# The bias of the values in the expert stage: added by VectorE as it empties PSUM, not by matmuls with a row of ones

## The chip, the cores and the metric

One core of one Trainium2 chip runs the whole kernel. The metric is the time of the device in microseconds, the median of three runs. One more execution was profiled; its rows give the time of every instruction on TensorE (PE; its weight loads are PEld), VectorE (DVE), ScalarE (ACT), GpSimd (POOL) and the DMA queue of SyncE (SP).

## What is computed

Two layers, each with an attention-like part and a feed-forward part, on 2 x 2048 tokens of 256 features. The change concerns the seam between the mixture of experts of the first layer and the attention of the second. Cut to that:

```
# first layer, second half: 8 experts, the token's best two are weighed in
for e in range(E):
    g = xf @ gate_proj[e].T
    u = xf @ up_proj[e].T
    o = silu(g) * u @ down_proj[e].T
    y = y + combine_w[:, None] * o
# second layer, attention: its input x is the normalized sum
vx = x @ wv_w.T + wv_b          # the values; wv_b is the bias of this case
...
o = einsum('bhts,bhsd->bhtd', softmax(att), vx)
```

## The kernel before

The kernel is five stages in a row (`phase_a` with `phase_t`, `phase_d`, `phase_m`, `phase_e`, `phase_f`), each a block in which every engine has its own written-out queue of instructions; semaphores order them, and a barrier stands between stages. Only `phase_m` is touched.

`phase_m` takes the 4096 tokens in NG = 8 groups of 512 (GT = 4 tiles of 128). For a group g it runs 8 experts; k = 8g + e counts them. TensorE's queue holds for each k `gate_up(k)` (8 records of 512 columns) and then `down(k-1)` (8 records of 256 columns). ScalarE applies SiLU to the gate, VectorE multiplies (`hidden`, L1007) and later adds the weighted result to X (`combine`, four pieces). Between the experts of group g stands the side work of its neighbours: the normalization, turn and routing of group g+1 (`turn2`, `choose`, VectorE's `scores`, `choice`, `shares`), and for group g-1 the operands of the next stage: `turn3` at e = 3, `queries` at e = 4, `values` at e = 5. All of these use the one PSUM tile psT; psV is a view of it. For the last group there is no further group beside it, so its side work stands alone at the end of the stage (the tail).

`values(g)` multiplies the turned tokens xoT with wv into psV, and closes each of its four tiles with a matmul of `ones` (one row of 128 ones) and `vbias` (one row of 256), which adds the bias. ScalarE's `keep_v(g)`, at e = 6, copies psV to the SBUF tile vst, whose layout is head, tile, 32 columns of which 16 are used. It waits for the values and, from the second group on, until the stores of the group before have landed (`d_stored`). GpSimd and ScalarE meanwhile split the queries and the tokens into three bf16 parts: `round_high` (ACT), a rest (POOL, L1067), `round_mid` (ACT), the last part (POOL, L1070). In ScalarE's queue of the tail `keep_v(7)` stands between `round_high(7, 1)` and `round_mid(7, 0)`. SP stores both parts and vst once `v_kept` and `low_done` say so, and the stage ends when these have landed.

TensorE waits with `turn2(g)` until `v_kept` says that the values of group g-3 are out of psT. `down(k)` waits for `hidden(k)` and, for its first two tiles, for the first half of `combine(k-1)`; `gate_up(k)` waits for `hidden(k-2)`. TensorE waits for wv, wa and the bias (`o_loaded`, L1237) ahead of `gate_up(0)`.

Of the kernel before, what the change touches and what calls it, by code (L numbers as in the profile page):

```python
# [5 lines left out]
P = 128  # L6
ALU = mybir.AluOpType
ACT = mybir.ActivationFunctionType
# [6 lines left out]
B, L, D, H = 2, 2048, 256, 16  # L15
d = D // H
# [3 lines left out]
KC = D // P  # L20
GT = 4
NG = NT // GT
# [36 lines left out]
def rstd(dve, ch, mv, ve, ti, tj, t, rs, nm):  # L59

    ch.link(dve.tensor_scalar(ve, mv[:, :, 1], EPS, None, ALU.add))
    ch.link(dve.tensor_scalar(ti, ve.bitcast(I32), 1, None, ALU.arith_shift_right))
    ch.link(dve.tensor_scalar(tj, ti, -1.0, MAGIC, ALU.mult, ALU.add))
    r = tj.bitcast(F32)
    for step in range(3):
        ch.link(dve.tensor_tensor(t, r, r, ALU.mult))  # L67
        ch.link(dve.scalar_tensor_tensor(t, t, -0.5, ve, ALU.mult, ALU.mult))
        ch.link(dve.scalar_tensor_tensor(rs, t, 1.5, r, ALU.add, ALU.mult))  # L69
        r = rs  # L70
    return dve.scalar_tensor_tensor(nm, mv[:, :, 0], -1.0, rs, ALU.mult, ALU.mult)
# [811 lines left out]
def phase_m(nc, T, W, xp, qp, vx):  # L883

    X, ident, mv2 = T["X"], T["ident"], T["mv2"]
    with ExitStack() as c:
        sb = lambda n, s, dt=F32: c.enter_context(nc.sbuf_tensor("m_" + n, s, dt))
# [12 lines left out]
        ceq = sb("ceq", [P, GT, NE, NE]); cgt = sb("cgt", [P, GT, NE, NE]); rank = sb("rank", [P, GT, NE])  # L900
        wsum = sb("wsum", [P, GT]); wt = [sb(f"wt{i}", [P, GT, NE]) for i in range(2)]
        sg = sb("sg", [P, 2, GTOK]); hh = sb("hh", [P, 2, GTOK])
        wv = sb("wv", [P, KC, D]); wa = sb("wa", [P, KC, P]); vbias = sb("vbias", [1, D]); ones = sb("ones", [1, P])
        part = sb("part", [P, 2, 3, KC, GTOK], BF16); rest = sb("rest", [P, 2, KC, GTOK]); qf = sb("qf", [P, KC, GTOK])
        vst = sb("vst", [P, H, GT, 32])
        psT = ps("psT", [P, KC, GTOK]); psG = [ps(f"psG{i}", [P, GTOK]) for i in range(2)]; psU = [ps(f"psU{i}", [P, GTOK]) for i in range(2)]
        psY = ps("psY", [P, GT, D])
        psV = psT[:].rearrange("p k (j c) -> p (k j) c", c=D)
# [10 lines left out]
        D_SHARE = 16 * 7  # L919
# [5 lines left out]
        @block.sync  # L925
        def _(sp):
            def store_operands(g):
                sp.wait_ge(v_kept, g + 1)
                sp.wait_ge(low_done, g + 1)
                b, t0 = g // (NG // B), g % (NG // B) * GTOK  # L930
                for a, dst in enumerate((xp, qp)):
                    for m in range(3):
                        sp.dma_start(dst[m, b].rearrange("(k p) t -> p k t", p=P)[:, :, t0:t0 + GTOK], part[:, a, m]).then_inc(d_stored, 16)
                sp.dma_start(vx[b * H:(b + 1) * H, :, t0 // P:t0 // P + GT].rearrange("h p k e -> p h (k e)"),
                             vst[:].rearrange("p h k e -> p h (k e)")).then_inc(d_stored, 16)

            sp.dma_start(gbias[:], W["bias"].to_broadcast([P, NE])).then_inc(p_loaded, 16)
            sp.dma_start(low[:].rearrange("p i j -> p (i j)"), W["low"].to_broadcast([P, NE * NE])).then_inc(p_loaded, 16)
            sp.dma_start(gw[:], W["gwT"].rearrange("(k p) e -> p k e", p=P)).then_inc(w_loaded, 16)
            for k in range(KC):  # L940
                sp.dma_start(wg[:, k], W["wgT"][k * P:(k + 1) * P]).then_inc(w_loaded, 16)
                sp.dma_start(wu[:, k], W["wuT"][k * P:(k + 1) * P]).then_inc(w_loaded, 16)
            sp.dma_start(wd[:], W["wdT"]).then_inc(w_loaded, 16)
            sp.dma_start(wv[:], W["wvT"].rearrange("(k p) n -> p k n", p=P)).then_inc(o_loaded, 16)
            sp.dma_start(wa[:], W["wa"].rearrange("(k p) n -> p k n", p=P)).then_inc(o_loaded, 16)
            sp.dma_start(vbias[:], W["wv_b"]).then_inc(o_loaded, 16)
            for g in range(NG):
                store_operands(g)
            sp.wait_ge(d_stored, NG * D_SHARE)

        @block.vector
        def _(dve):
            v = nc.vector
            ch = Chain(dve, chain)
# [42 lines left out]
            def shares(g):  # L997
                ch.link(v.tensor_tensor(sel[:], sel[:], sco[:], ALU.mult))
                ch.link(v.tensor_reduce(wsum[:], sel[:], AX.X, ALU.add))
                ch.link(v.tensor_scalar(wsum[:], wsum[:], 1e-20, None, ALU.add))  # L1000
                ch.link(v.reciprocal(wsum[:], wsum[:]))
                v.tensor_tensor(wt[g % 2][:], sel[:], wsum[:].unsqueeze(2).to_broadcast([P, GT, NE]), ALU.mult).then_inc(weights, 1)

            def hidden(k):
                dve.wait_ge(silu_done, k + 1)
                dve.wait_ge(gu_done, k + 1)
                v.tensor_tensor(hh[:, k % 2], psU[k % 2][:], sg[:, k % 2], ALU.mult).then_inc(h_done, 1)  # L1007

            def combine(k):

                g, e = k // NE, k % NE
                if e == 0:
                    dve.wait_ge(weights, g + 1)
                dve.wait_ge(down_done, k + 1)
                dve.wait_ge(y_used, GT * k)
                for j in range(GT):
                    xs = X[:, GT * g + j]
                    v.scalar_tensor_tensor(xs, psY[:, j], wt[g % 2][:, j, e:e + 1], xs, ALU.mult, ALU.add).then_inc(y_used, 1)  # L1018

            rstd(v, ch, mv2[:], ve2[:], ti2[:], tj2[:], tt2[:], rs2[:], nm2[:]).then_inc(stats2, 1)  # L1020
            ch.link(v.memset(ones[:], 1.0))
            dve.sem_inc(staged, 1)
            dve.wait_ge(p_loaded, 32)
            scores(0)
            choice()
# [1 line left out]
            for k in range(NG * NE + 1):  # L1027
                g, e = k // NE, k % NE
                if k < NG * NE:
                    hidden(k)  # L1030
                if k >= 1:
                    combine(k - 1)
                if e == 0 and g >= 1:
                    dve.wait_ge(y_used, GT * k)
                    moments(g - 1)
                if e == 4 and g + 1 < NG:
                    scores(g + 1)
                if e == 5 and g + 1 < NG:
                    choice()
                if e == 6 and g + 1 < NG:  # L1040
                    shares(g + 1)

        @block.gpsimd
        def _(pool):
# [33 lines left out]
        def _(act):  # L1078
            a = nc.scalar
# [34 lines left out]
                act.wait_ge(q_done, g + 1)  # L1114
                a.activation(qf[:], psT[:], ACT.Copy).then_inc(q_kept, 1)

            def keep_v(g):
                act.wait_ge(v_done, g + 1)
                if g >= 1:
                    act.wait_ge(d_stored, g * D_SHARE)  # L1120
                a.activation(vst[:, :, :, 0:d].rearrange("p h t e -> p t h e"), psV.rearrange("p j (h e) -> p j h e", h=H), ACT.Copy).then_inc(v_kept, 1)

            def round_high(g, i):
                if i == 0:
                    act.wait_ge(turned3_kept, g + 1)
# [8 lines left out]
                a.activation(part[:, i, 1], rest[:, i], ACT.Copy).then_inc(mid, 1)  # L1134

            normalize2(0)
            act.wait_ge(staged, 2)
            keep2(0)
            exps(0)
            for g in range(NG + 1):  # L1140
                for e in range(NE):
                    k = g * NE + e
                    if g < NG:
                        act.wait_ge(g_done, k + 1)
                        if k >= 2:
                            act.wait_ge(h_done, k - 1)
                        a.activation(sg[:, k % 2], psG[k % 2][:], ACT.Silu).then_inc(silu_done, 1)  # L1147
                    more, past = g + 1 < NG, g >= 1
                    if e == 0 and more:
                        normalize2(g + 1)  # L1150
                    if e == 1 and g >= 2:
                        round_mid(g - 2, 1)
                    if e == 2 and more:
                        keep2(g + 1)
                    if e == 3 and more:
                        exps(g + 1)
                    if e == 3 and past:
                        normalize3(g - 1)
                    if e == 4 and past:
                        keep3(g - 1)  # L1160
                        round_high(g - 1, 0)
                    if e == 5 and past:
                        keep_q(g - 1)
                        round_high(g - 1, 1)
                    if e == 6 and past:
                        keep_v(g - 1)
                    if e == 7 and past:
                        round_mid(g - 1, 0)
            round_mid(NG - 1, 1)
# [2 lines left out]
        def _(pe):  # L1172
            t = nc.tensor
# [52 lines left out]
            def values(g):  # L1226
                pe.wait_ge(q_kept, g + 1)
                for j in range(GT):
                    for k in range(KC):
                        t.matmul(psV[:, j], xoT[:, k, j * P:(j + 1) * P], wv[:, k], start=(k == 0), stop=False)  # L1230
                    last = t.matmul(psV[:, j], ones[:], vbias[:], start=False, stop=True)
                last.then_inc(v_done, 1)

            pe.wait_ge(w_loaded, 96)
# [4 lines left out]
            for g in range(NG + 1):  # L1239
                for e in range(NE):  # L1240
                    k = g * NE + e
# [616 lines left out]
```

## Time and profile before

| | us |
|---|---|
| median of 3 runs (2907.66 to 2918.67) | 2913.27 |
| the profiled execution | 2921.22 |
| its span, first to last instruction | 2919.1 |
| TensorE busy in the span | 2487.4 (85%) |
| VectorE busy | 2016.9 (69%) |
| ScalarE busy | 1447.0 (50%) |
| GpSimd busy | 317.6 (11%) |
| `phase_m`, from the barrier to the first load of `phase_e` | 611.7 to 1096.1 |

### The profile page before, as it was taken

How to read it: one execution, taken by the hardware profiler on the slowest of the kernel's cores; microseconds unless marked ns; L12 is line 12 of the kernel's file. 1: busy time of each engine (PE TensorE's matmuls, PEld its weight loads, DVE VectorE, ACT ScalarE, POOL GpSimd, SP SyncE). 2: the span in 40 equal slices, each digit the busy share in tenths (PEclk: the TensorE clock that was granted, in tenths of full speed). 3: DMA queues.
4: the chain of work that ended last, by engine and by line, in shares of the span. 5: the costliest groups of instructions: out<-in, count | busy, mean ns of one | idle time of the engine just before them, and what ended most of it. 6: DMA issues, size and time to landing. Idle time of an engine off the chain costs nothing. (4 is left out here: it accounts for less than half of the span.)

```text
span 2919.1 us, 51009 instructions
## 1 busy us (share of the span) xinstructions
PE 2487.4 (85%) x17586; PEld 1160.2 (40%) x17736; DVE 2016.9 (69%) x3774; ACT 1447.0 (50%) x1827; POOL 317.6 (11%) x652
## 2 busy tenths in 40 slices
PE   4604689849999967999999999999999999996787
PEld 3403567625655531333232332323323323323666
DVE  6477333335545529899898998989989989953455
ACT  4401233322343320666666666666666666674443
POOL 2400134421211220000000000000000000002000
PEclk9755797869999985999999999999999999998999
DMA  3343554310211221100101010100101010100000
GB/s 130 123 126 79 150 157 125 103 57 1 66 43 36 72 70 44 47 20 26 31 16 31 16 30 17 30 25 22 30 16 30 16 31 16 30 5 6 15 22 22
DMA packets 127953, 140.70 MB, mean 48 GB/s; under 512 B 27489, under 2 KB 103522, under 8 KB 127074
## 3 DMA queue, kind: packets, MB, share of 16 engines
q1 hardware_dynamic: 127714, 137.43, 16.6%
q8 instruction: 160, 2.62, 0.4%
q14 instruction: 79, 0.65, 0.1%
HBM read 82.43 MB, written 54.53 MB: 47 GB/s over the span
## 5 line engine op out<-in xcount | busy, mean ns | idle before, releaser
L1384 DVE TENSOR_REDUCE e_mx<-e_psM 128x1 f32<-128x512 f32 x2048 | 1315.5, 686 | 136.3 <-PE e_psM L1496 129.6
L1471 ACT ACTIVATE e_Pt<-e_psS 128x1024 f32<-128x1024 f32 x1024 | 993.0, 1021 | 530.9 <-PE e_psS L1505 527.6
L1496 PE MATMUL e_psM<-e_XS,e_QS 96*128 96x512 bf16 x2048 | 725.7, 394 | 35.1 <-DMA e_XS<-xp 25.4
L1505 PE MATMUL e_psS<-e_QS,e_XS 128*128 128x512 bf16 x1898 | 581.2, 382 | 25.3 <-issue 15.3
L1516 PE MATMUL e_psO<-e_Pt,e_Vh 128*32 128x512 f32 x4096 | 547.1, 606 | 0.7 <-ACT e_Pt L1471 0.7
L1496 PEld LDWEIGHTS e_psM<-e_XS,e_QS 96*128 96x128 bf16 x2048 | 198.3, 97 | 675.0 <-DVE e_mx L1384 471.2
L1505 PEld LDWEIGHTS e_psS<-e_QS,e_XS 128*128 128x128 bf16 x2048 | 197.9, 99 | 218.8 <-ACT e_Pt L1471 28.3
L1147 ACT ACTIVATE m_sg<-m_psG 128x512 f32<-128x512 f32 x64 | 38.2, 597 | 278.5 <-PE m_psG L1203 278.5
L1516 PEld LDWEIGHTS e_psO<-e_Pt,e_Vh 128*32 128x32 f32 x4096 | 80.8, 108 | 216.0 <-issue 214.4
L1446 POOL TENSOR_TENSOR e_M<-e_mneg,e_one 128x16 bf16<-128x16 f32 x32 | 7.1, 221 | 1452.9 <-DVE e_mneg L1389 1452.9
L1007 DVE TENSOR_TENSOR m_hh<-m_psU,m_sg 128x512 f32<-128x512 f32 x64 | 44.2, 691 | 146.4 <-PE m_psU L1203 146.3
L1018 DVE SCALAR_TENSOR_TENSOR X<-m_psY,m_wt,X 128x256 f32<-128x256 f32 x256 | 106.1, 477 | 54.5 <-PE m_psY L1211 54.5
L745 DVE COPY d_S<-d_psS 16x128 f32<-16x128 f32 x126 | 35.4, 281 | 139.9 <-PE d_psS L869 138.9
L1203 PE MATMUL m_psG<-m_xnT,m_wg 128*128 128x512 f32 x256 | 123.4, 605 | 0.3 <-issue 0.3
L1211 PE MATMUL m_psY<-m_wd,m_hh 128*128 128x256 f32 x512 | 121.0, 379 | 1.1 <-DVE X L1018 1.1
L1203 PE MATMUL m_psU<-m_xnT,m_wu 128*128 128x512 f32 x256 | 120.3, 592 | 0.0
L1211 PEld LDWEIGHTS m_psY<-m_wd,m_hh 128*128 128x128 f32 x512 | 97.2, 190 | 41.5 <-issue 31.6
L487 PE MATMUL t_psT<-ident,t_later 128*128 128x128 f32 x64 | 13.9, 356 | 100.1 <-DMA t_later<-tt 100.1
L1770 PE MATMUL f_psY<-wd,f_hp 128*128 128x256 f32 x384 | 58.3, 297 | 46.3 <-DVE f_hp L1710 46.2
L855 PE MATMUL d_psS<-d_S,d_whole 128*128 128x128 f32 x504 | 87.6, 326 | 0.0
L855 PEld LDWEIGHTS d_psS<-d_S,d_whole 128*128 128x128 f32 x504 | 74.1, 226 | 7.2 <-issue 3.1
L802 ACT ACTIVATE d_S<-d_psS 16x128 f32<-16x128 f32 x126 | 33.8, 268 | 84.8 <-PE d_psS L869 84.1
(236 smaller groups left out, 2359.8 us busy)
## 6 DMA issues: line engine op xcount, KB each, us to landing
e_QS<-qp SPq DMA_DIRECT2D x192, 64.0 KB, 2.5
e_XS<-xp SPq DMA_DIRECT2D x192, 64.0 KB, 2.6
kv<-a_vs SPq DMA_DIRECT2D x8, 1024.0 KB, 5.2
d_kn<-kv SPq DMA_DIRECT2D x32, 256.0 KB, 3.1
d_kg<-kv SPq DMA_DIRECT2D x64, 128.0 KB, 2.6
d_tbd<-tn SPq DMA_DIRECT2D x128, 64.0 KB, 2.1
vx<-m_vst SPq DMA_DIRECT2D x8, 1024.0 KB, 6.3
e_Vh<-vx SPq DMA_DIRECT2D x32, 256.0 KB, 2.8
```

The costliest lines, as they stand in the source:

```text
L855: last = t_.matmul(psS[:, b, q, 0:4 * d], whole[:], S[:, b, q], start=True, stop=False, skip_group_check=True)
L1007: v.tensor_tensor(hh[:, k % 2], psU[k % 2][:], sg[:, k % 2], ALU.mult).then_inc(h_done, 1)
L1018: v.scalar_tensor_tensor(xs, psY[:, j], wt[g % 2][:, j, e:e + 1], xs, ALU.mult, ALU.add).then_inc(y_used, 1)
L1147: a.activation(sg[:, k % 2], psG[k % 2][:], ACT.Silu).then_inc(silu_done, 1)
L1203: last = t.matmul(o[k % 2][:], w[:, kc, e], xnT[g % 2][:, kc], start=(kc == 0), stop=(kc == KC - 1))
L1211: last = t.matmul(psY[:, j], hh[:, k % 2, j * P:(j + 1) * P], wd[:, k % NE], start=True, stop=True)
L1384: v.reduce_max(mx[r % 2][:, t, q:q + 1], psM[place(t * NQC + q) % MB][:], AX.X).then_inc(max_used, 1)
L1471: a.activation(Pt[kt % 2][:, half * 2 * QC:(half + 1) * 2 * QC], psS[half][:].rearrange("p a c -> p (a c)"), ACT.Exp, scale=float(d) ** -0 ...
L1496: t_.matmul(psM[at % MB][:], QS[r % RING][0:KR, t * P:(t + 1) * P], XS[r % RING][0:KR, q * QC:(q + 1) * QC], start=True, stop=True).then_i ...
L1505: last = t_.matmul(psS[half][:, q], XS[r % RING][:, kt * P:(kt + 1) * P], QS[r % RING][:, q0:q0 + QC], start=True, stop=True)
L1516: last = t_.matmul(psO[32 * j:32 * j + 32], Vh[r % 2][:, kt], Pt[kt % 2][:, j * QC:(j + 1) * QC], start=(kt == 0), stop=(kt == KT - 1))
L1770: last = t.matmul(psY[:, j], hp[:, m % 2, part, j * P:(j + 1) * P], wd[:, m], start=(m == 0 and j % 2 == 0 and part == 0), stop=(m == HC - ...
```

## The change

The ones are gone, and `vbias` becomes a full tile: one DMA writes the row of 256 to all 128 partitions. `values` ends each tile with its second matmul. `keep_v` moves from ScalarE to VectorE and becomes an addition: PSUM plus the bias, repeated over the four tiles, into vst. In VectorE's queue it stands at e = 6 behind `combine(k-1)` and ahead of `shares`, and once more behind the loop for the last group. Its waits go with it; for the first group they include the zeros and ones that GpSimd writes into vst (`staged`) and the loads. ScalarE's own wait for `staged` goes.

```diff
-        wv = sb("wv", [P, KC, D]); wa = sb("wa", [P, KC, P]); vbias = sb("vbias", [1, D]); ones = sb("ones", [1, P])
+        wv = sb("wv", [P, KC, D]); wa = sb("wa", [P, KC, P]); vbias = sb("vbias", [P, D])
...
-            sp.dma_start(vbias[:], W["wv_b"]).then_inc(o_loaded, 16)
+            sp.dma_start(vbias[:], W["wv_b"].to_broadcast([P, D])).then_inc(o_loaded, 16)
...
+            def keep_v(g):
+                dve.wait_ge(v_done, g + 1)
+                if g == 0:
+                    dve.wait_ge(staged, 1)
+                    dve.wait_ge(o_loaded, 48)
+                if g >= 1:
+                    dve.wait_ge(d_stored, g * D_SHARE)
+                v.tensor_tensor(vst[:, :, :, 0:d].rearrange("p h t e -> p t h e"), psV.rearrange("p j (h e) -> p j h e", h=H),
+                                vbias[:].rearrange("p (h e) -> p h e", h=H).unsqueeze(1).to_broadcast([P, GT, H, d]), ALU.add).then_inc(v_kept, 1)
...
-            ch.link(v.memset(ones[:], 1.0))
-            dve.sem_inc(staged, 1)
...
+                if e == 6 and g >= 1:
+                    keep_v(g - 1)
...
+            keep_v(NG - 1)
...
-            def keep_v(g):
-                act.wait_ge(v_done, g + 1)
-                if g >= 1:
-                    act.wait_ge(d_stored, g * D_SHARE)
-                a.activation(vst[:, :, :, 0:d].rearrange("p h t e -> p t h e"), psV.rearrange("p j (h e) -> p j h e", h=H), ACT.Copy).then_inc(v_kept, 1)
...
-            act.wait_ge(staged, 2)
...
-                    if e == 6 and past:
-                        keep_v(g - 1)
...
-                        t.matmul(psV[:, j], xoT[:, k, j * P:(j + 1) * P], wv[:, k], start=(k == 0), stop=False)
-                    last = t.matmul(psV[:, j], ones[:], vbias[:], start=False, stop=True)
+                        last = t.matmul(psV[:, j], xoT[:, k, j * P:(j + 1) * P], wv[:, k], start=(k == 0), stop=(k == KC - 1))
```

TensorE's queue in the tail, before: one turn, the queries, the values of the last group.

```order
L1178 MATMUL m_psT<-ident,m_xo 128x128 x8
L1223 MATMUL m_psT<-m_xoT,m_wa 128x512 x2
L1230 MATMUL m_psT<-m_wv,m_xoT 128x256 x2
L1231 MATMUL m_psT<-m_vbias,m_ones 128x256
L1230 MATMUL m_psT<-m_wv,m_xoT 128x256 x2
L1231 MATMUL m_psT<-m_vbias,m_ones 128x256
L1230 MATMUL m_psT<-m_wv,m_xoT 128x256 x2
L1231 MATMUL m_psT<-m_vbias,m_ones 128x256
L1230 MATMUL m_psT<-m_wv,m_xoT 128x256 x2
L1231 MATMUL m_psT<-m_vbias,m_ones 128x256
```

The same place after; in the body the values stand in the same form between a `down` and a `gate_up`.

```order
L1178 MATMUL m_psT<-ident,m_xo 128x128 x8
L1224 MATMUL m_psT<-m_xoT,m_wa 128x512 x2
L1232 MATMUL m_psT<-m_wv,m_xoT 128x256 x8
```

Four pairs of values with a ones-row matmul behind each have become eight values matmuls in a row.

VectorE's queue after, at e = 6 of the second group: `combine` (L1028), the new `keep_v` (L1016), `shares` (L998 to L1002), the next `hidden` (L1007). Before, the rows of L998 followed those of `combine` directly.

```order
L1028 SCALAR_TENSOR_TENSOR X<-m_psY,m_wt,X 128x256 [waits m_y_used,m_down_done]
L1028 SCALAR_TENSOR_TENSOR X<-m_psY,m_wt,X 128x256 x3
L1016 TENSOR_TENSOR m_vst<-m_psT,m_vbias 128x4x16x16 [waits m_o_loaded,m_staged,m_v_done]
L998 TENSOR_TENSOR m_sel<-m_sel,m_sco 128x32
L999 TENSOR_REDUCE m_wsum<-m_sel 128x4 [waits m_chain]
L1000 TENSOR_SCALAR m_wsum<-m_wsum 128x4 [waits m_chain]
L1001 RECIPROCAL m_wsum<-m_wsum 128x4 [waits m_chain]
L1002 TENSOR_TENSOR m_wt<-m_sel,m_wsum 128x32 [waits m_chain]
L1007 TENSOR_TENSOR m_hh<-m_psU,m_sg 128x512 [waits m_gu_done,m_silu_done]
```

One operation has come in between `combine` and `shares`.

ScalarE's queue in the tail, before: `keep_q` (L1115), `round_high` (L1130), `keep_v` (L1121), the two `round_mid` (L1134).

```order
L1115 ACTIVATE m_qf<-m_psT 128x1024 [waits m_q_done]
L1130 ACTIVATE m_part<-m_qf 128x1024 [waits m_q_kept]
L1121 ACTIVATE m_vst<-m_psT 128x4x16x16 [waits m_d_stored,m_v_done]
L1134 ACTIVATE m_part<-m_rest 128x1024 [waits m_rested] x2
```

And after, the lines being L1126, L1135 and L1139 now.

```order
L1126 ACTIVATE m_qf<-m_psT 128x1024 [waits m_q_done]
L1135 ACTIVATE m_part<-m_qf 128x1024 [waits m_q_kept]
L1139 ACTIVATE m_part<-m_rest 128x1024 [waits m_rested] x2
```

The roundings follow each other with nothing that waits for TensorE between them.

## Rows read from the trace of the kernel before

**Rows 1.** Busy us (instructions) by engine in two stretches, granted clock, DMA share.
```profile
640.00:1050.00 410.00, 405.73 (x1415) 244.83 (x1414) 207.70 (x548) 134.61 (x191) 73.36 (x118) 1.00 0.13 39
1050.00:1096.00 46.00, 16.28 (x53) 9.25 (x51) 6.37 (x21) 9.98 (x12) 15.18 (x19) 0.70 0.37 114
```

**Rows 2.** The page's groups: busy us, mean ns | idle before, what ended it.
```profile
L1147 ACT ACTIVATE m_sg<-m_psG 128x512 f32<-128x512 f32 x64 | 38.2, 597 | 278.5 <-PE m_psG L1203 278.5
...
L1007 DVE TENSOR_TENSOR m_hh<-m_psU,m_sg 128x512 f32<-128x512 f32 x64 | 44.2, 691 | 146.4 <-PE m_psU L1203 146.3
...
L1211 PEld LDWEIGHTS m_psY<-m_wd,m_hh 128*128 128x128 f32 x512 | 97.2, 190 | 41.5 <-issue 31.6
```

**Rows 3.** Waits, 610 to 1100 us: total us, times, longest.
```profile
PE m_psT L1178 <- ACT m_xo L1096: 14.3, 7, 10.0
```

**Rows 4.** Timeline, TensorE around the first values: start, us, engine, line, what.
```profile
712.89 1.03 PE L1230 MATMUL m_psT<-m_wv,m_xoT 128*128 128x256 f32 x4
...
719.53 1.98 PE L1203 MATMUL m_psG<-m_xnT,m_wg 128*128 128x512 f32 x4
...
721.35 1.88 PE L1203 MATMUL m_psU<-m_xnT,m_wu 128*128 128x512 f32 x4
...
724.79 1.88 PE L1203 MATMUL m_psG<-m_xnT,m_wg 128*128 128x512 f32 x4
...
726.51 1.88 PE L1203 MATMUL m_psU<-m_xnT,m_wu 128*128 128x512 f32 x4
...
728.22 1.89 PE L1211 MATMUL m_psY<-m_wd,m_hh 128*128 128x256 f32 x8
...
729.95 1.88 PE L1203 MATMUL m_psG<-m_xnT,m_wg 128*128 128x512 f32 x4
...
733.38 1.89 PE L1211 MATMUL m_psY<-m_wd,m_hh 128*128 128x256 f32 x8
```

**Rows 5.** One line, the ones-row matmuls: ns min/median/max, first and last start.
```profile
L1231 PE MATMUL m_psT<-m_vbias,m_ones x64: 374/426/478, 713.8 to 1079.2; 1*128 1x256 f32 x64
```

**Rows 6.** One line of the last stage, ns min/median/max: PSUM and SBUF, added.
```profile
L1682 DVE TENSOR_TENSOR X<-X,f_psT x8: 1221/1222/1222, 2661.0 to 2876.7; 128x1024 f32 x6, 128x1024 f32<-128x1024 f32 x2
```

**Rows 7.** Timeline, VectorE and GpSimd at e = 6, and 10 us later.
```profile
724.99 1.66 DVE L1018 SCALAR_TENSOR_TENSOR X<-m_psY,m_wt,X 128x256 f32<-128x256 f32 x4 [0.94 <-PE m_psY L1211]
...
727.42 0.19 DVE L1002 TENSOR_TENSOR m_wt<-m_sel,m_wsum 128x32 f32<-128x32 f32 x1
...
728.33 2.13 POOL L1070 TENSOR_TENSOR m_part<-m_rest,m_part 128x1024 bf16<-128x1024 f32 x1 [13.87 <-ACT m_part L1134]
...
738.64 2.13 POOL L1070 TENSOR_TENSOR m_part<-m_rest,m_part 128x1024 bf16<-128x1024 f32 x1 [8.19 <-ACT m_part L1134]
...
738.86 1.95 DVE L966 TENSOR_SCALAR m_ve<-m_mv 128x4 f32<-128x4 f32 x1
```

**Rows 8.** Timeline, the tail of the stage: ScalarE, GpSimd, SP.
```profile
1072.75 1.06 ACT L1130 ACTIVATE m_part<-m_qf 128x1024 bf16<-128x1024 f32 x1
...
1073.89 2.12 POOL L1067 TENSOR_TENSOR m_rest<-m_qf,m_part 128x1024 f32<-128x1024 f32 x1 [2.77 <-ACT m_part L1130]
...
1079.62 1.02 ACT L1121 ACTIVATE m_vst<-m_psT 128x1024 f32<-128x1024 f32 x1 [5.81 <-PE m_psT L1231]
1080.54 1.99 ACT L1134 ACTIVATE m_part<-m_rest 128x1024 bf16<-128x1024 f32 x2
1081.67 4.20 POOL L1070 TENSOR_TENSOR m_part<-m_rest,m_part 128x1024 bf16<-128x1024 f32 x2 [5.66 <-ACT m_part L1134]
1085.94 1.43 SPq L933 DMA_DIRECT2D xp<-m_part  x3
```

**Rows 9.** Timeline, TensorE at the start of the stage.
```profile
624.72 1.97 PE L1178 MATMUL m_psT<-ident,m_xn 128*128 128x128 f32 x8 [39.46 <-DMA m_wd<-in_wdT]
...
631.78 3.63 PE L1203 MATMUL m_psG<-m_xnT,m_wg 128*128 128x512 f32 x4 [0.33 <-issue]
```

**Rows 10.** DMA issues, 2600 to 2660 us: KB each, us to landing.
```profile
f_obias<-in_out_b SPq DMA_DIRECT2D x1, 128.0 KB, 3.0
```

## The prediction

> **What bounds the kernel now.** The change touches one stage of five, the mixture of experts with the operands for the attention behind it. So I first read the busy time by stretch [rows 1], to see which engine that stage hangs on. From 640 to 1050 us TensorE's records cover 405.7 of 410 us at full granted clock (1.00, the 2.4 GHz level), VectorE 207.7, ScalarE 134.6. From 1050 to 1096 us, the end of the stage, TensorE is busy for 16.3 of 46 us at 0.70: there it is not the bound.
>
> A TensorE that is always busy could still be one that waits in small pieces, so I read next what the two helpers of the experts wait for [rows 2]: TensorE, both, 146 us and 278 us. In return TensorE waited 14.3 us for ScalarE's normalized tile, 10.0 of it once, at the stage's end [rows 3]: that leaves some 0.7 us a group. So in the body the end moves by what TensorE's own queue loses; in the tail it is a chain of engines one behind the other.
>
> Third comes the timeline of TensorE around `values(g-1)` [rows 4]. The block of 24 records (two for each fp32 matmul) takes 719.53 - 712.89 = 6.64 us. Four times it goes from values to a ones-row matmul. Behind the block, eight records of the same form as the values' (128x128 weights, 256 columns, `down`) take 729.95 - 728.22 = 1.73 us, 0.216 a record. 24 records at that pace would be 5.2 us; 1.4 us of the block are gaps where weights of one row and of 128 rows follow each other. They go with the ones-row matmuls. There are 64 records of these [rows 5], 8 in each of 8 groups.
>
> **The body, TensorE.** After the change the block is 16 records of one form: 16 x 0.216 = 3.46 us. It saves 6.64 - 3.46 = 3.18 us a group. The gate matmuls right behind it take 721.35 - 719.53 = 1.82 us, against 726.51 - 724.79 = 1.72 for the same four one expert later [rows 4], which I put down to the last ones-row weights: 0.10 more. That makes 3.28 us a group. Seven of the eight blocks stand in the body: 7 x 3.28 = 23.0 us, all on the path if nobody else is late. The eighth is in the tail.
>
> **The body, VectorE.** It takes the move out of PSUM, with the bias read beside it. The trace has no such operation in this stage, but the residual of the last stage reads 1024 elements from PSUM and 1024 from SBUF [rows 6]: 1.22 us. From below, ScalarE's copy out of the same tile bounds it at 1.02 [rows 8]. I take 1.22, the same operation on the same engine. It stands behind `combine(8g+5)` and ahead of `shares` and `hidden(8g+7)`, so the question is how late these become. In old times `combine` ends at 724.99 + 1.66 = 726.65 [rows 7], minus the 3.28 that TensorE gains 723.4. `keep_v` then runs to 724.6, `shares` (five operations, the last one over at 727.61, so 0.96 us) to 725.6, `hidden` (0.69 [rows 2]) to 726.2. TensorE wants `hidden(8g+7)` at `down(8g+7)`, 733.38 - 3.28 = 730.1, and with it the first half of `combine(8g+6)`, 0.83 us, which as before can start only once `down(8g+6)` is through. `keep_v` could take 4.2 us until the two were late (730.1 - 723.4 - 0.96 - 0.69 - 0.83): the price is zero, and its cover is the 5.16 us that TensorE needs for each expert (729.95 less 724.79).
>
> One collision is new. GpSimd's subtraction starts at 728.33, in new times 725.0, now in the middle of `shares`; before, `shares` was over by then [rows 7]. That this can hurt is shown 10 us later: a VectorE operation of 4 elements took 1.95 us, from 738.86 to 740.81, and ended 0.04 us behind the GpSimd operation that had begun at 738.64 (2.13 us). If `shares` is held until 727.2, it ends at about 727.8, `hidden` at 728.5 and the half of `combine(8g+6)` at 729.3. Still 0.8 us ahead of 730.1, so again zero, but this is the thinnest cover in the forecast. The Trainium skill bears on this on its page "SBUF — State Buffer", section "Who interferes with whom": a VectorE instruction in a two-port mode, or with two SBUF inputs against a reading GpSimd instruction, is locked out for the whole other instruction, and one with at most one SBUF input is not. By that rule `keep_v` itself (PSUM and one SBUF input) goes free and `shares` is held; the row of 1.95 us agrees with the holding part. The sum is the same with it or without.
>
> **The body, ScalarE and the queues.** ScalarE loses eight copies of 1.02 us; it is idle around them, and no wait of TensorE hangs on them but at `turn2`, a quarter of a group later: nothing. The wait for the stores moves to VectorE, with `shares`, `hidden` and `combine` behind it. ScalarE waits for the same count one expert earlier, at `round_high`, and TensorE's values hang on that, so it adds nothing. GpSimd and SP get the same work.
>
> **The tail.** Here the old order costs more than the matmuls. In ScalarE's queue `keep_v(7)` stood ahead of both `round_mid`. It waited 5.8 us for the last ones-row matmul [rows 8], then the two roundings ran from 1080.54, GpSimd from 1081.67 to 1085.87, and SP issued the stores at 1085.94. With `keep_v` gone from there, `round_mid(7, 0)` follows `round_high` (1072.75 + 1.06 = 1073.8) and is done at 1074.9. `round_mid(7, 1)` needs GpSimd's second rest, done at 1073.89 + 2.12 = 1076.0, and runs to 1077.1. GpSimd starts its pair at 1076.05 and ends at 1080.3. That is 5.6 us earlier. VectorE's side must not be later: values take 3.46 us from 1072.77, with their end 1076.4, `keep_v` 1077.7. Cover 2.6 us. Behind the stores nothing changes. The tail gives 5.6 us.
>
> **The start.** The bias arrives as 128 rows, 128 KB, not as 1 KB. A load of the same form in the last stage landed in 3.0 us [rows 10]. TensorE asks for it only ahead of the first gate matmul, at 631.78, 7 us after the large weight loads issued before it had landed (624.72) [rows 9]. If it queues behind them the price is zero; if all of its time pushed them back, 3.0. I take zero, the order of issue being what is nearest. The memset of the ones goes: VectorE waits there anyway.
>
> **Sum.** 23.0 + 5.6 = 28.6 us. The profiled execution took 2921.2 us (span 2919.1), so it would become 2892.6; it lies 8 us above the median of the runs, 2913.27, and from that I forecast 2884.7.
>
> **Rivals.**
> (a) Only the records go and the gaps stay, because something else made them. 8 records x 0.216 = 1.73 us a group, x 7 = 12.1, with the tail's 5.6: 17.7, so 2895.6. Against it: in the eight `down` records, same form, no such gap. 7%.
> (b) The tail gives little, if the values there run at the low clock (the stretch's mean is 0.70), or the roundings find another wait. The move away from ScalarE alone would be worth its 1.02 us: 23.0 + 1.0 = 24.0, so 2889.3. Half the clock on all 16 records would put `keep_v`'s end at 1072.77 + 6.9 + 0.2 + 1.2 = 1081.1, still 4.8 us ahead of 1085.9. 7%.
> (c) The weight loads become bare. At 0.190 us each [rows 2], 16 of them unhidden would add 3.0 us to 3.46 and leave 0.2 us a group, 1.4 in all, and with the tail 7: 2906. Against it: `down` has the same loads and runs at 0.216 a record [rows 4]. 3%. The Trainium skill has this on "TensorE: Matmul & The Clock Gate", section "Part 3: Packing small matmuls — row/col tiling": weight loads overlap running matmuls only when the row group differs. The `down` rows disagree with it, and they decide.
> (d) Slower: VectorE becomes the bound at `keep_v`. The point from which it decides is 4.2 us for that one operation, or 2.0 us if GpSimd also holds `shares`. Each us over it costs about 8. To be slower by more than 0.5% it would have to give back 28.6 and 14.6 more, 5.4 us a group, so to take 9.6 us, over 9 ns an element. At 10 us it would be 8 x 5.8 = 46, less 28.6: +18, 2931. For it speaks that bias and target go in pieces of 16 elements, which the residual's do not; against it that ScalarE writes the same pieces at 1 ns an element [rows 8]. 3%.
>
> **How the numbers follow.** Forecast 80%, (a) 7%, (b) 7%, (c) 3%, (d) 3%. The forecast's own range is 2884.7 +- 11, twice the spread of the three runs to each side (5.6 and 5.4), since the next stage's clock may rise a moment sooner or later. That reaches to 2873.7 and takes in (b); (a) with 2 us of that spread gives 2898. Range 2873.5 to 2898; (c) and (d) stay out, with some of the forecast's edge. A measurement of this kernel tells about 0.5%, 14.6 us, from no change. Faster by more (under 2898.7): the forecast, (b) and nearly all of (a), 0.92. Within: the rest of (a) and (c), 0.05. Slower: (d), 0.03.
>
> **What would show it.** Right: the values block of 16 records takes 3.4 to 3.5 us, with the next gate matmuls 1.72 behind it; `keep_v` on VectorE is 1.22 us, eight times; TensorE's waits for VectorE stay near zero; the start of the attention stage comes 28 to 29 us earlier relative to the first gate matmul; the last GpSimd operation of the stage ends some 5.6 us sooner behind its `round_high`. Wrong: a line of waits of `psY` or `psG` on `hh` or `X`; a weight load idle beside each values record; VectorE ending later than GpSimd in the tail; a later first gate matmul because of the bias; or an attention stage whose own length has changed by more than some us.

## The result and the profile after

| | before | after |
|---|---|---|
| median of 6 runs, us | 2915.22 (2907.66 to 2919.07) | 2883.61 (2877.69 to 2887.69) |
| span of the profiled execution, us | 2919.1 | 2881.4 |
| the stage, from its first VectorE row to the first row of the next one | 484.43 | 455.84 |

The ratio is 0.989, with a 95% interval of 0.9873 to 0.9908: 27 to 37 us faster. The forecast was 28.6 us and 2884.7. The two profiled spans differ by 37.7 us, of which the stage has 28.59. The rest lies in stages that nobody changed: 7.2 us ahead of it (the stage began at 604.59 and not at 611.76) and 1.9 behind it. In the eleven profiled executions of this study, the changed kernel and the experiments among them, that beginning lies anywhere between 598.6 and 611.8, and what follows the stage between 1821.0 and 1825.3. So I compare stages, and take whole times only with their intervals.

The same two stretches as in [rows 1], with their new limits: busy us and instructions of TensorE, weight loads, VectorE, ScalarE and GpSimd, granted clock, DMA share, GB/s.

```profile
632.00:1020.00 388.00, 383.73 (x1361) 239.35 (x1360) 225.12 (x555) 128.70 (x185) 73.47 (x117) 1.00 0.14 41
1020.00:1060.00 40.00, 13.07 (x45) 8.37 (x43) 7.60 (x22) 9.12 (x11) 15.22 (x19) 0.72 0.43 131
```

TensorE still fills the body, at the upper clock; VectorE has gone from 51% of it to 58%. What TensorE waits for (total us, times, longest) answers to [rows 3] and has no new line:

```profile
PE m_psT L1180 <- ACT m_xo L1107: 14.3, 7, 10.0
PE m_psT L1225 <- ACT m_xoT L1122: 1.1, 1, 1.1
PE m_psT L1232 <- ACT m_qf L1126: 1.1, 1, 1.1
...
PE m_psY L1213 <- DVE X L1028: 1.1, 1, 1.1
```

Its timeline around the first values, against [rows 4]:

```profile
705.93 3.62 PE L1232 MATMUL m_psT<-m_wv,m_xoT 128*128 128x256 f32 x16
...
709.39 1.88 PE L1205 MATMUL m_psG<-m_xnT,m_wg 128*128 128x512 f32 x4
...
711.10 1.88 PE L1205 MATMUL m_psU<-m_xnT,m_wu 128*128 128x512 f32 x4
```

The block is 709.39 - 705.93 = 3.46 us, where it was 6.64, and the gate matmuls behind it 1.71, where they were 1.82. The addition itself, eight times (ns min/median/max):

```profile
L1016 DVE TENSOR_TENSOR m_vst<-m_psT,m_vbias x8: 1210/1211/1225, 716.3 to 1046.4; 128x1024 f32<-128x1024 f32 x8
```

And the place where it stands in VectorE's queue, with GpSimd, against [rows 7]. The rows are from the first group that has an addition.

```profile
714.75 1.66 DVE L1028 SCALAR_TENSOR_TENSOR X<-m_psY,m_wt,X 128x256 f32<-128x256 f32 x4 [0.94 <-PE m_psY L1213]
...
716.33 1.21 DVE L1016 TENSOR_TENSOR m_vst<-m_psT,m_vbias 128x1024 f32<-128x1024 f32 x1
...
718.08 2.13 POOL L1081 TENSOR_TENSOR m_part<-m_rest,m_part 128x1024 bf16<-128x1024 f32 x1 [10.58 <-ACT m_part L1139]
...
718.31 1.95 DVE L1002 TENSOR_TENSOR m_wt<-m_sel,m_wsum 128x32 f32<-128x32 f32 x1
...
720.18 0.68 DVE L1007 TENSOR_TENSOR m_hh<-m_psU,m_sg 128x512 f32<-128x512 f32 x1
720.78 1.65 DVE L1028 SCALAR_TENSOR_TENSOR X<-m_psY,m_wt,X 128x256 f32<-128x256 f32 x4
...
723.14 1.89 PE L1213 MATMUL m_psY<-m_wd,m_hh 128*128 128x256 f32 x8
```

This is the collision that was forecast: the last of the `shares`, 32 elements, takes 1.95 us and ends 0.05 us behind GpSimd's operation; it took 0.19 before. The same row is 1.95 us long in all six groups that have `shares` behind an addition. It costs nothing: the product and half of the combination are done at 721.6, and `down` starts at 723.14.

The tail, against [rows 8]:

```profile
1042.66 1.06 ACT L1135 ACTIVATE m_part<-m_qf 128x1024 bf16<-128x1024 f32 x1
...
1043.62 1.04 ACT L1139 ACTIVATE m_part<-m_rest 128x1024 bf16<-128x1024 f32 x1
1043.79 2.13 POOL L1078 TENSOR_TENSOR m_rest<-m_qf,m_part 128x1024 f32<-128x1024 f32 x1 [2.61 <-ACT m_part L1135]
1045.88 4.21 POOL L1081 TENSOR_TENSOR m_part<-m_rest,m_part 128x1024 bf16<-128x1024 f32 x2
1045.96 1.06 ACT L1139 ACTIVATE m_part<-m_rest 128x1024 bf16<-128x1024 f32 x1 [1.30 <-POOL m_rest L1078]
1046.44 1.23 DVE L1016 TENSOR_TENSOR m_vst<-m_psT,m_vbias 128x1024 f32<-128x1024 f32 x1 [17.38 <-PE m_psT L1232]
1050.17 1.43 SPq L933 DMA_DIRECT2D xp<-m_part  x3
```

From the start of `round_high` to GpSimd's last end it is 1050.09 - 1042.66 = 7.43 us, and was 1085.87 - 1072.75 = 13.12. GpSimd works through without a gap, and VectorE ends 2.4 us ahead of it.

### The profile page after: what moved, and what is told of

Read it like the earlier page. It is cut to its first block and busy times, and to the rows that moved or that the text cites. A ratio compares the mean times of both kernels' runs of the same rounds, so it can differ in the third digit from the quotient of the medians.

```text
span 2881.4 us, 51029 instructions
## 1 busy us (share of the span) xinstructions
PE 2454.3 (85%) x17672; PEld 1141.4 (40%) x17672; DVE 2037.4 (71%) x3781; ACT 1438.9 (50%) x1819; POOL 318.5 (11%) x652
## 5 line engine op out<-in xcount | busy, mean ns | idle before, releaser
L1506 PE MATMUL e_psS<-e_QS,e_XS 128*128 128x512 bf16 x2048 | 612.5, 381 | 16.1 <-issue 14.5
L1028 DVE SCALAR_TENSOR_TENSOR X<-m_psY,m_wt,X 128x256 f32<-128x256 f32 x256 | 106.0, 476 | 48.7 <-PE m_psY L1213 48.7
L1007 DVE TENSOR_TENSOR m_hh<-m_psU,m_sg 128x512 f32<-128x512 f32 x64 | 44.2, 690 | 111.9 <-PE m_psU L1205 111.8
L1213 PEld LDWEIGHTS m_psY<-m_wd,m_hh 128*128 128x128 f32 x512 | 97.2, 190 | 41.5 <-issue 31.6
L487 PE MATMUL t_psT<-ident,t_later 128*128 128x128 f32 x64 | 13.6, 349 | 100.3 <-DMA t_later<-tt 100.3
L1771 PEld LDWEIGHTS f_psY<-wd,f_hp 128*128 128x128 f32 x384 | 51.2, 196 | 57.5 <-DVE f_hp L1711 55.9
L1205 PEld LDWEIGHTS m_psU<-m_xnT,m_wu 128*128 128x128 f32 x256 | 48.8, 191 | 61.8 <-issue 61.8
```

Of the source, the lines that this page charges most:

```text
L1205: last = t.matmul(o[k % 2][:], w[:, kc, e], xnT[g % 2][:, kc], start=(kc == 0), stop=(kc == KC - 1))
L1213: last = t.matmul(psY[:, j], hh[:, k % 2, j * P:(j + 1) * P], wd[:, k % NE], start=True, stop=True)
L1506: last = t_.matmul(psS[half][:, q], XS[r % RING][:, kt * P:(kt + 1) * P], QS[r % RING][:, q0:q0 + QC], start=True, stop=True)
L1771: last = t.matmul(psY[:, j], hp[:, m % 2, part, j * P:(j + 1) * P], wd[:, m], start=(m == 0 and j % 2 == 0 and part == 0), stop=(m == HC - ...
```

## The experiments

Each was profiled once; those with a ratio were also timed. This table cuts each stage at the same rows: the first VectorE row, the first gate matmul, the last group's normalization on ScalarE, the last `round_high`, GpSimd's last end, the next stage.

| | to the first gate | to the tail | to `round_high` | to GpSimd's end | to the next stage | stage |
|---|---|---|---|---|---|---|
| before | 20.0 | 430.9 | 10.1 | 13.1 | 10.3 | 484.4 |
| after | 20.2 | 408.0 | 9.9 | 7.4 | 10.3 | 455.8 |
| no_ones | 20.1 | 408.1 | 10.0 | 10.0 | 10.3 | 458.5 |
| move_only | 20.0 | 431.2 | 10.1 | 7.4 | 11.0 | 479.6 |
| tail_only | 20.2 | 430.7 | 10.1 | 7.4 | 10.8 | 479.2 |
| full_rows | 20.0 | 419.7 | 10.1 | 13.3 | 10.3 | 473.4 |
| grouped | 20.0 | 424.0 | 10.0 | 13.6 | 10.3 | 478.0 |
| after, again | 20.1 | 407.9 | 9.9 | 7.4 | 10.4 | 455.7 |
| keep_x2 | 20.0 | 408.1 | 10.0 | 7.4 | 10.3 | 455.8 |
| keep_x4 | 20.3 | 414.2 | 10.1 | 7.4 | 10.3 | 462.4 |
| keep_x6 | 20.3 | 441.6 | 10.1 | 7.4 | 10.3 | 489.7 |

**The matmuls alone.** The ones-row matmuls go from the kernel before, so its values lack the bias; ScalarE copies as it did.

```diff
-                        t.matmul(psV[:, j], xoT[:, k, j * P:(j + 1) * P], wv[:, k], start=(k == 0), stop=False)
-                    last = t.matmul(psV[:, j], ones[:], vbias[:], start=False, stop=True)
+                        last = t.matmul(psV[:, j], xoT[:, k, j * P:(j + 1) * P], wv[:, k], start=(k == 0), stop=(k == KC - 1))
```

> The ones-row matmuls are left out (so the values carry no bias), and the copy stays with ScalarE where it was. Theory (the records and the gaps beside them go together): the values block falls from 6.64 to 3.46 us and the next gate matmuls from 1.82 to 1.72, 3.28 us in each of seven groups, 23.0; in the tail ScalarE's copy waits 3.2 us less, so the stage is 26.2 us shorter than before. Rival (only the records go, the gaps stay): 1.73 x 7 + 1.7 = 13.8 us. Rival (weight loads become bare): 1.4 to 2 us.

The stage took 458.54 us, 25.9 less than before (26.2 expected): 22.8 in the body and 3.1 in the tail. Ratio 0.9908 (0.9873 to 0.9943). Both rivals, 13.8 and 2 us, are out. All that the change gains in the body is TensorE's.

**The move alone.** The ones-row matmuls stay and VectorE copies, at the places where the changed kernel adds.

```diff
+            def keep_v(g):
+                dve.wait_ge(v_done, g + 1)
...
+                v.tensor_copy(vst[:, :, :, 0:d].rearrange("p h t e -> p t h e"), psV.rearrange("p j (h e) -> p j h e", h=H)).then_inc(v_kept, 1)
...
+                if e == 6 and g >= 1:
+                    keep_v(g - 1)
...
+            keep_v(NG - 1)
...
-                    if e == 6 and past:
-                        keep_v(g - 1)
```

> The copy out of PSUM is VectorE's, the ones-row matmuls stay. Theory: nothing in the body (VectorE has 4.2 us of cover at that place); in the tail the roundings no longer stand behind the copy, GpSimd would end 5.6 us sooner, but the values end at the old time and VectorE's copy 1.2 us behind them, so 5.1 us. Rival (the move away from ScalarE is worth its 1.02 us only): 1.0 us. Rival (VectorE late at the copy in the body): slower than before by us, with TensorE waiting on hh or X.

The stage took 479.64 us, 4.8 less; the body kept its length (431.2 and 430.9). The ratio, 0.9989 (0.9975 to 1.0003), can't tell so little. The order of the ends is as expected: the copy is last, 1077.19, with GpSimd done at 1076.52.

```profile
1072.31 4.21 POOL L1081 TENSOR_TENSOR m_part<-m_rest,m_part 128x1024 bf16<-128x1024 f32 x2
...
1075.96 1.23 DVE L1015 COPY m_vst<-m_psT 128x1024 f32<-128x1024 f32 x1 [20.63 <-PE m_psT L1234]
1077.21 1.43 SPq L933 DMA_DIRECT2D xp<-m_part  x3
```

**The order alone.** In the kernel before, ScalarE's last copy goes behind the two roundings.

```diff
-                    if e == 6 and past:
+                    if e == 6 and past and g < NG:
                         keep_v(g - 1)
...
             round_mid(NG - 1, 1)
+            keep_v(NG - 1)
```

> The kernel before, with one thing changed: in the tail ScalarE's copy of the last values stands behind both roundings and not ahead of them. Ones-row matmuls and ScalarE's copy stay. Theory (it is the place in the queue, not the engine, that costs the tail): the roundings no longer wait, GpSimd's pair starts 5.6 us sooner behind round_high, the copy ends last, about 1.1 us behind the old end of the values, so the stage is 5.0 us shorter. Rival (VectorE is needed for it): 0 to 1 us.

The stage took 479.21 us, 5.2 less (5.0 expected), with ScalarE still copying; with VectorE copying it was 4.8. So the tail's gain is that of a place in a queue; which engine copies hardly matters to it.

**Where the gaps come from.** The ones-row matmuls get 128 rows, the lower 127 of zeros.

```diff
-        wv = sb("wv", [P, KC, D]); wa = sb("wa", [P, KC, P]); vbias = sb("vbias", [1, D]); ones = sb("ones", [1, P])
+        wv = sb("wv", [P, KC, D]); wa = sb("wa", [P, KC, P]); vbias = sb("vbias", [P, D]); ones = sb("ones", [P, P])
...
-            sp.dma_start(vbias[:], W["wv_b"]).then_inc(o_loaded, 16)
+            sp.dma_start(vbias[:], W["wv_b"].to_broadcast([P, D])).then_inc(o_loaded, 16)
...
-            ch.link(v.memset(ones[:], 1.0))
+            ch.link(v.memset(ones[:], 0.0))
+            ch.link(v.memset(ones[0:1], 1.0))
```

> The ones-row matmuls get 128 rows (one row of ones above 127 of zeros, the bias in all rows), same count, same columns, same result. Theory (the gaps come from one row and 128 rows taking turns): 24 records of one pace, 5.18 us for the block, 1.72 behind it, 1.56 us a group, so 10.9 in the body and 1.5 in the tail, 12.4 us. Rival (the gaps belong to the third matmul on a PSUM tile or to the bias operand): block 6.6 us, 0 us.

TensorE's timeline of that kernel:

```profile
701.64 1.03 PE L1231 MATMUL m_psT<-m_wv,m_xoT 128*128 128x256 f32 x4
702.50 0.59 PE L1232 MATMUL m_psT<-m_vbias,m_ones 128*128 128x256 f32 x2
702.93 1.03 PE L1231 MATMUL m_psT<-m_wv,m_xoT 128*128 128x256 f32 x4
...
706.82 1.88 PE L1204 MATMUL m_psG<-m_xnT,m_wg 128*128 128x512 f32 x4
708.54 1.88 PE L1204 MATMUL m_psU<-m_xnT,m_wu 128*128 128x512 f32 x4
```

The block is 5.18 us and the gate matmuls 1.72, as expected, with the same number of matmuls. The body is 11.2 us shorter (10.9 expected), ratio 0.995 (0.9926 to 0.9973). A matmul of 128 rows is cheaper here than one of a single row. The tail gave nothing (13.3 for 13.1), against 1.5 expected: TensorE was still at the low clock when the values began. Their first four records take 1.87 us there, against 0.86 in the body:

```profile
1050.60 2.07 PE L1231 MATMUL m_psT<-m_wv,m_xoT 128*128 128x256 f32 x4 [1.11 <-ACT m_qf L1116]
1052.47 1.06 PE L1232 MATMUL m_psT<-m_vbias,m_ones 128*128 128x256 f32 x2
```

**How often they meet.** Same matmuls as before, but the four ones-row matmuls first.

```diff
                 for j in range(GT):
+                    t.matmul(psV[:, j], ones[:], vbias[:], start=(j % 2 == 0), stop=False, skip_group_check=True)
+                for j in range(GT):
                     for k in range(KC):
-                        t.matmul(psV[:, j], xoT[:, k, j * P:(j + 1) * P], wv[:, k], start=(k == 0), stop=False)
-                    last = t.matmul(psV[:, j], ones[:], vbias[:], start=False, stop=True)
+                        last = t.matmul(psV[:, j], xoT[:, k, j * P:(j + 1) * P], wv[:, k], start=False, stop=(k == KC - 1), skip_group_check=True)
```

> The same matmuls as before, same rows, same count, but the four ones-row matmuls of a group stand together ahead of the eight values matmuls, so one row and 128 rows meet twice in a group and not eight times. Theory (each meeting costs its share of the 1.56 us of gaps, 0.195 us): the block from its first record to the next gate matmul takes 24 x 0.216 + 0.2 to 0.4 = 5.4 to 5.6 us, 1.2 us less in each of seven groups, stage 8 us shorter. Rival (a ones-row record is slow by itself, 0.31 us each): 6.6 us, nothing gained.

```profile
702.05 1.89 PE L1211 MATMUL m_psY<-m_wd,m_hh 128*128 128x256 f32 x8
...
703.87 1.99 PE L1229 MATMUL m_psT<-m_vbias,m_ones 1*128 1x256 f32 x8
...
705.79 3.72 PE L1232 MATMUL m_psT<-m_wv,m_xoT 128*128 128x256 f32 x16
...
709.35 1.88 PE L1203 MATMUL m_psG<-m_xnT,m_wg 128*128 128x512 f32 x4
711.06 1.88 PE L1203 MATMUL m_psU<-m_xnT,m_wu 128*128 128x512 f32 x4
```

The block is 709.35 - 703.87 = 5.48 us. Eight records on one row take 1.92, hardly over eight of 128 rows (1.73), so the single row is not slow by itself; the `down` ahead has become 0.09 longer (1.82). That is 1.18 us a group, 8.3 in seven. The body was 6.9 shorter, since the clock rose 1.2 us later in the first expert (its four up matmuls took 2.95 us and not 1.72). The whole stage is 6.4 us shorter, for 8 expected; the tail's 0.5 us more comes with values that ran in part at the low clock. Ratio 0.9971 (0.9958 to 0.9984). Two meetings in a group cost 0.4 us, eight cost 1.56: some 0.2 each.

**How much cover VectorE had.** The changed kernel, with the addition n times over in the body.

```diff
-                v.tensor_tensor(vst[:, :, :, 0:d].rearrange("p h t e -> p t h e"), psV.rearrange("p j (h e) -> p j h e", h=H),
...
+                for _ in range(n if g < NG - 1 else 1):
+                    if _:
+                        ch.link(last)
+                    last = v.tensor_tensor(vst[:, :, :, 0:d].rearrange("p h t e -> p t h e"), psV.rearrange("p j (h e) -> p j h e", h=H),
...
+                last.then_inc(v_kept, 1)
```

> The same twice over, 2.5 us. The prediction had put the point from which VectorE is late at 2.0 us if GpSimd holds the shares. Theory of the prediction: 0.4 to 0.5 us late in six groups, 3 us in the stage. Rival (the hold ends with GpSimd's operation, whenever the shares begin, so it takes from the cover only what the addition has not used already, and the point stays at 4.3): no wait of TensorE, stage as in the changed kernel to 0.3 us.

The stage is 455.82 us, as after. In the timeline the first of the `shares` is held for 1.55 us and ends 0.05 behind GpSimd, and `down` still starts on time at 726.53, 3.44 us behind its gate matmuls:

```profile
719.71 2.47 DVE L1019 TENSOR_TENSOR m_vst<-m_psT,m_vbias 128x1024 f32<-128x1024 f32 x2
...
721.47 2.13 POOL L1085 TENSOR_TENSOR m_part<-m_rest,m_part 128x1024 bf16<-128x1024 f32 x1 [10.58 <-ACT m_part L1143]
722.10 1.55 DVE L998 TENSOR_TENSOR m_sel<-m_sel,m_sco 128x32 f32<-128x32 f32 x1
```

> The changed kernel with the addition done four times over in the body (once in the tail), 5.1 us in place of 1.2. Cover by the trace of the changed kernel: the addition starts at 716.33, down(8g+7) at 723.14; with 0.96 for the shares, 0.69 for the product and 0.83 for half of the combination it may take 4.3 us. Theory (that is the cover): TensorE is 0.8 us late in six groups, nothing in the seventh, which has no shares, so the stage is 5 us longer than in the changed kernel. Rival (the addition is covered by TensorE's whole expert, 5.16 us): 0. Rival (every us of VectorE's counts): 27 us.

The stage is 462.39 us, 6.6 over after's, ratio to before 0.9939 (0.992 to 0.9958). TensorE now waits:

```profile
716.13 1.88 PE L1209 MATMUL m_psU<-m_xnT,m_wu 128*128 128x512 f32 x4
718.51 1.97 PE L1217 MATMUL m_psY<-m_wd,m_hh 128*128 128x256 f32 x8 [0.51 <-DVE X L1032]
```

`down` starts 718.51 - 716.13 = 2.38 us behind the start of the up matmuls, where it is 1.72 undisturbed: 0.66 late, six times, 4.0 us. The seventh is the miss of the expectation: the last `down` of the stage waits 2.98 us and not 1.06, as no gate matmuls stand ahead of it. Together 5.9 of the 6.6 us. The four additions take 4.99 us, so the cover of the other six is 4.99 - 0.66 = 4.3 us.

> The same six times over, 7.6 us. Theory: 3.3 us late in six groups and 2.3 in the seventh, 22 us more than the changed kernel in the stage, with TensorE waiting for hh or X. Rival (every us counts): 45 us. Rival (VectorE has the group's idle time to give): under 5 us.

The stage is 489.74 us, 33.9 over after's, where 22 were expected; ratio to before 1.0027 (1.0009 to 1.0044). TensorE waits seven times, and six of these waits are the same:

```profile
PE m_psY L1217 <- DVE X L1032: 23.6, 7, 5.5
```

The first of them, and the third:

```profile
724.44 1.88 PE L1209 MATMUL m_psU<-m_xnT,m_wu 128*128 128x512 f32 x4
729.34 2.82 PE L1217 MATMUL m_psY<-m_wd,m_hh 128*128 128x256 f32 x8 [3.02 <-DVE X L1032]
731.96 2.75 PE L1209 MATMUL m_psG<-m_xnT,m_wg 128*128 128x512 f32 x4
...
840.93 1.97 PE L1217 MATMUL m_psY<-m_wd,m_hh 128*128 128x256 f32 x8 [3.02 <-DVE X L1032]
842.73 1.88 PE L1209 MATMUL m_psG<-m_xnT,m_wg 128*128 128x512 f32 x4
```

`down` is 3.2 us late (729.34 - 724.44 - 1.72), as the cover says. In the first group it then takes 2.62 us for 1.73, and the gate matmuls 2.59 for 1.72: 1.8 us more, at a granted clock of 0.83 in the 10 us around it. In the third group it takes 1.80 behind the same wait, and the clock stays at 1.00.

```profile
725.00:735.00 10.00, 6.98 (x18) 3.73 (x17) 8.16 (x21) 2.44 (x6) 0.00 (x0) 0.83 0.00 0
840.00:850.00 10.00, 9.07 (x35) 6.06 (x36) 9.06 (x24) 1.54 (x2) 2.90 (x5) 1.00 0.07 23
```

From one block of values to the next, the six groups are 4.95, 4.80, 3.26, 6.16, 4.93 and 3.25 us longer than in the changed kernel, 27.4 together. Two of them pay the 3.2 us of lateness and next to nothing else, four pay 1.6 to 3.0 us on top, with TensorE in part at its lower level. The last `down` waited 5.5 us and not 1.1, 4.4 more, and ran at the lower level too, 1.8 more. That makes 33.6 of the 33.9 us. Why the same wait brings the lower level in four groups and not in two, no run shows.

**The changed kernel again**, on the chip on which `no_ones`, `move_only` and `full_rows` ran.

> The changed kernel beside the three others on the same chip. Theory: the stage is 28.6 us shorter than before, the whole kernel the same, as long as the stages around it keep their length; what the first result showed beyond that (31.6 us in the medians) does not come from the stage and may come back differently here. Rival (something outside of the stage became shorter too): over 31 us again, with the other stages 3 us shorter in its profile.

Its stage was 455.71 us, its median 2888.42 against 2915.04, ratio 0.9888 (0.9856 to 0.992): 26.6 us in the medians, where the first comparison had 31.6. The stages behind it took 1824.5 us, those of before 1822.9, those of the first profile of after 1821.0. What exceeded 28.6 us did not come back.

No version's stage beat the changed kernel's.

## Why the prediction was right

**Block and body.** 3.46 us for 16 records, and 0.11 less behind them; 22.9 us in the body, against 23.0. That the gaps would go with the ones rows was the choice on which the term hung. `no_ones` shows it (22.8), and `full_rows` and `grouped` show why: a change between one row and 128 rows costs some 0.2 us, and there were eight in a group. The 0.10 behind the block, which the prediction put down to the last ones-row weights, is also confirmed: it is gone in every kernel whose block ends on 128 rows.

**VectorE.** 1.21 us measured for 1.22, taken from the residual of another stage. The pieces of 16 elements cost nothing here. The cover of 4.2 us was 4.3 by `keep_x4`, and 7.51 - 3.18 = 4.3 by `keep_x6`. What failed was the second figure of rival (d), "2.0 us if GpSimd also holds `shares`": I had taken the half of the combination at its latest and then added any growth of the addition on top of the hold. The hold has a fixed end, so growth is first taken out of the hold. `keep_x2`, with 2.47 us, had no wait.

**Price beyond the cover.** Rival (d) priced each us over the cover at 8 us in the stage. That was mis-sized too: in `keep_x6` the addition was 3.2 us over the cover, 25.6 us by that price, and the stage grew by 33.9. Two things were missing. TensorE ran in part at the low clock behind five of the seven waits. And the cover is not the same in all groups: the last `down` has none of the 3.4 us of gate and up matmuls ahead of it. Rival (d) as a whole stayed far off.

**The collision.** Forecast for GpSimd at 725.0 and `shares` over at 727.8 on the prediction's scale; on the same scale (6.96 us added) it is 725.04 and 727.2, since of the five operations it was the last that was held, and nothing was left to do behind it. By the rule in the Trainium skill, "SBUF — State Buffer", section "Who interferes with whom", the addition with its one SBUF input goes free, and an operation with two is held for the whole of a GpSimd operation that reads SBUF. The trace agrees on both: 1.21 to 1.23 us for all eight additions, the last of them inside a GpSimd operation, and 1.95 for one of 32 elements, held to GpSimd's end.

**Queues.** The prediction has ScalarE wait for the stores one expert ahead of `keep_v`. In the program `round_high` for the tokens, which has this wait, stands at e = 4, two experts ahead of it. The term of zero is not touched.

**Tail.** 5.69 us for 5.6, plus 0.16 ahead of it, as the clock rose a little sooner: from the queries to the values it was 4.74 us for 4.89. `tail_only` shows that it is the order in ScalarE's queue. Rival (b) had a real core, though: in `full_rows` and `grouped` the tail's values did run in part at the low clock. In `grouped` 16 such records took 5.41 us, against 3.72 here. At that pace the changed kernel's values would end at 1048.1 and the addition at 1049.4, still 0.7 ahead of GpSimd, so the gain of the tail would have stood.

**Start.** 0.2 us later than before to the first gate matmul. But kernels with the small load lie between 20.0 and 20.2 as well (`move_only`, `tail_only`), those with the large one between 20.0 and 20.3, so no cost of the load is shown; zero stands.

**Weight loads.** Rival (c) is out: 16 records with 128-row loads of 0.190 us took 3.46 us. The rule of the page "TensorE: Matmul & The Clock Gate", section "Part 3: Packing small matmuls — row/col tiling" of the Trainium skill, by which loads hide only when the row group differs, is contradicted here. Loads of 128 rows behind matmuls of 128 rows are hidden: 0.216 us a record, start to start, with a load of 0.190 us for each. The gaps, 0.2 us each, come where the rows differ.

**The whole.** 2883.61 for 2884.7, and 28.59 us in the stage for 28.6. The medians' 31.6 us agree with it within their interval, no closer.

## What to carry to other kernels

A small matmul that only adds a row can cost more than its columns: look at the start-to-start times around it, not at its own duration, and count how often the number of rows changes. Work moved to an engine with idle time is free up to a cover that can be computed from the timeline (from its place in the queue to the first thing that the bound engine wants behind it), at each place anew, and beyond it costs more than one for one where the bound engine's clock falls, as it did in four of six groups. In a tail, an operation that waits for a slow engine and stands ahead of ready work on its queue can cost nearly what it waits (5.8 us of wait here, 5.2 of stage); moving it behind is a gain of its own.

## What the runs showed that I had not expected

- A ones-row matmul with 128 rows, 127 of them zeros, was faster than with one: 5.18 us for the block against 6.64.
- A TensorE that waited 3.0 us ran the next 12 records at about two thirds of the pace in the first group of `keep_x6` (5.2 us for 3.45), and at nearly full pace in the third and the sixth, behind the same wait. The waits of 0.5 us in `keep_x4` had no such effect in any group (its `down` took 1.80).
- The moment at which the clock rises after a pause moved by a us or more between kernels whose work there is the same: in the tail the values' first four records took 1.87 us in `full_rows` and 1.07 in the kernel before (1073.84 less 1072.77, a ones-row gap included). Terms of 1 to 2 us at such places are not to be had from one profile.
